# Dummy matmuls in pairs, the FFN's scales ahead of a reciprocal root, and a layer norm spread over the tiles

## The chip, the cores and the metric

The kernel runs on one core of a Trainium2 chip. The metric is device time in microseconds, median of three runs.

## What is computed

x has 1024 tokens of 256 features. A layer norm is followed by one of four experts, chosen by token id; then a second layer norm and an FFN whose inputs are rounded to 8 bits per token and whose weights are rounded to -1, 0 or 1. Cut to what matters:

```python
h = layernorm(x)
for e in range(4):                     # W = ctx_2048[e], 256x256, for gate, up and down alike
    g = silu(h @ W.T); u = h @ W.T
    out = where(expert_ids == e, (g * u) @ W.T, out)
x = x + out
h2 = layernorm(x)
# bit_linear(x, w, b): x rounded to max|x|/127 per token, w to {-1,0,1}*mean|w|
gate = silu(bit_linear(h2, gate_w, gate_b))     # 256 -> 1024
val = bit_linear(h2, val_w, val_b)
x = x + bit_linear(gate * val, out_w, out_b)    # 1024 -> 256
```

## The kernel before

The tokens are sorted by expert on the chip and gathered by POOL's indirect transfers into eight tiles of 128 tokens (x_sb). Tiles are worked in pairs b = 0 to 3. Almost all tiles hold one expert only. TensorE and VectorE read the expert numbers of the tiles and the numbers of the three edge tiles from memory into registers; on TensorE one dummy matmul (warm, 128x384, its result is not used) stands ahead of each such load.

There is no planner: each engine has one hand-written list, run in order, and waits on semaphores (the `@block` functions).

- First part, per pair: stats1, rstd (POOL, a power), norm (even tile on VectorE, odd one on ScalarE), transpose_h, copy_ht, product (with the expert's matrix), silu, make_gu, transpose_g, copy_gt, project, add_y. There are six entries: four pairs and two for the edge tiles. Between these, VectorE rounds the FFN's weights (quantise(i, c), 12 parts), with a sign map from ScalarE (find_side) and the mean from total_weights on TensorE and make_gamma on VectorE. scale_bias, POOL's split_bias and six transfers on SP bring the bias to bias_rows.
- Second layer norm, per pair: stats2_ (VectorE), make_rstd2 (POOL), norm2_even (VectorE), norm2_odd (ScalarE), find_scale (VectorE: the largest value, step_x and scale_x), round_h2 (ScalarE). coefficients(b) on POOL splits scale_x into three bf16 parts, so that the bias can be added by a matmul over coef_t, and makes deq. transpose_q(b) brings the pair's rounded values (qt_ps) and the parts (ct_ps) into PSUM bank 7, and copy_qt(b) copies both out on ScalarE, with one semaphore.
- Loop over the tiles j: gate_value(j, c) makes half c of gate and value (two banks each), gate_act on ScalarE, make_hid on VectorE (lines 783 to 789), the largest value (L798) and the scales (L803 to L813), rounding of hid on POOL (L411), transpose_hidden (L968), hid_t on ScalarE (L537), output (L979), finish (L794) and the scatter on POOL (L329). TensorE's order in pass j is gate_value(j+2, 0), transpose_hidden(j), gate_value(j+2, 1), output(j).

Stats of pairs 2 and 3 stand ahead of the loop. Their norms and scales stand in passes 0 and 1 on VectorE; POOL makes their coefficients in pass 1; ScalarE rounds all four tiles after pass 2's gate_act; TensorE transposes q in passes 1 and 2. The results of output(0) to output(2) all go to bank 6, as bank 7 holds qt_ps; later ones alternate. hidt_ps, of the hidden transposes, uses banks 0 and 1.

Of the kernel before, what the change touches and what calls it, by code (L numbers as in the profile page):

```python
# [15 lines left out]
P = 128  # L16
# [34 lines left out]
def build(nc, x, ids, consts, pairs16, eyes, ctx_t, gate_t, val_t, out_t, gate_b, val_b, out_b, out):  # L51
    with ExitStack() as stack:
# [118 lines left out]
        qt_ps = bank[7][:, 0:256].bitcast(F16).rearrange("p (j k t) -> p j k t", j=2, k=KD)  # L171
        ct_ps = bank[7][:, 256:384].bitcast(BF16).rearrange("p (j t) -> p j t", j=2)
# [59 lines left out]
        qt_made = sem("qt_made")  # L232
        gv_done = sem("gv_done")
# [26 lines left out]
        def o_ps(j):  # L260

            return o_banks[j % 2 if j >= 3 else 0]
# [46 lines left out]
        def _(pool):  # L309
# [30 lines left out]

            def make_x1b(t):
                pool.wait_ge(y_added, X1_READY[t // 2])
                pool.tensor_tensor(x1b[:, t, :], x_sb[:, t, :], out_b_sb[:, :], ALU.add).then_inc(x1b_made, 1)
# [55 lines left out]
            make_rstd2(1)  # L399
            pool.wait_ge(gamma_made, 6)  # L400
            pool.wait_ge(made, 10)
            coefficients(0)
            coefficients(1)
            make_rstd2(2)
            make_rstd2(3)
            make_x1b(0)
            make_x1b(1)
            for j in range(TILES):
                if j < LAST:
# [3 lines left out]
                if j == 1:  # L413
                    coefficients(2)
                    coefficients(3)
# [8 lines left out]
        def _(act):  # L424
# [36 lines left out]
            def norm_odd(b, rs, sh, ready, done):  # L461
                act.wait_ge(ready, b + 1)
                t = 2 * b + 1
# [3 lines left out]
            def norm1_odd(b):  # L467
                norm_odd(b, rstd, shift, shift_made, h_odd_made)

            def norm2_odd(b):  # L470
                norm_odd(b, rstd2, shift2, shift2_made, h2_odd_made)
# [6 lines left out]
            def copy_qt(b):  # L478
                act.wait_ge(qt_done, b + 1)
                act.activation(qt[:, pair(b), :, :].rearrange("p j k t -> p (j k t)"),  # L480
                               qt_ps.rearrange("p j k t -> p (j k t)"), ACT.Identity, bias=unlift[:, :])
                act.activation(flat(coef_t[:, pair(b), :]), flat(ct_ps), ACT.Copy).then_inc(qt_made, 1)
# [24 lines left out]
            silu(3)  # L507
            silu(4)
            find_side(2, 0)
# [7 lines left out]
            round_h2(1)  # L517
            norm2_odd(1)
            copy_qt(0)
# [3 lines left out]
            for j in range(TILES + 1):  # L523
                for c in range(CH):
# [7 lines left out]
                    if c == 0 and j >= 2:  # L532
# [6 lines left out]
                        if j in (3, 4):  # L539
                            copy_qt(j - 1)  # L540
                if j == 0:
                    copy_qt(1)
                if j == 1:
                    norm2_odd(2)
                    norm2_odd(3)
                if j == 2:
                    for t in range(4, TILES):
                        round_h2(t)
# [9 lines left out]
        def _(dve):  # L558
# [168 lines left out]
            stats1(2)  # L727
            make_gu(0)
            norm1_even(2)
            quantise(1, 0)  # L730
# [382 lines left out]
```

## Time and profile before

| | |
|---|---|
| median of 3 runs | 98.08 us (97.57 to 99.61) |
| profiled execution | 97.09 us, span 95.3 us |
| TensorE busy | 70.7 us (74%) |
| VectorE busy | 68.9 us (72%) |
| ScalarE busy | 53.2 us (56%) |
| POOL busy | 45.1 us (47%) |
| chain of waits, by engine | TensorE 45%, VectorE 22%, issue 14%, ScalarE 9% |

The span runs from the first to the last instruction; some time lies around it. A matmul's duration includes its way through the array, so a busy TensorE isn't one at its peak. The granted clock is shown as a part of 2.4 GHz. All times in the trace are counted from the start of the span.

### The profile page before, as it was taken

How to read it: one execution, taken by the hardware profiler on the slowest of the kernel's cores; microseconds unless marked ns; L12 is line 12 of the kernel's file. 1: busy time of each engine (PE TensorE's matmuls, PEld its weight loads, DVE VectorE, ACT ScalarE, POOL GpSimd, SP SyncE). 2: the span in 40 equal slices, each digit the busy share in tenths (PEclk: the TensorE clock that was granted, in tenths of full speed). 3: DMA queues.
4: the chain of work that ended last, by engine and by line, in shares of the span. 5: the costliest groups of instructions: out<-in, count | busy, mean ns of one | idle time of the engine just before them, and what ended most of it. 6: DMA issues, size and time to landing. Idle time of an engine off the chain costs nothing.

```text
span 95.3 us, 1425 instructions
## 1 busy us (share of the span) xinstructions
PE 70.7 (74%) x406; PEld 43.8 (46%) x410; DVE 68.9 (72%) x199; ACT 53.2 (56%) x82; POOL 45.1 (47%) x86
## 2 busy tenths in 40 slices
PE   0124778696989999995429880999999999994710
PEld 0112124483869998884212320525555454553600
DVE  0384795554485948887499999999667999799620
ACT  5044982445769559026464546359959547295500
POOL 7006778382020040020773766088846587762470
PEclk9999999999999999999996699759999999999999
DMA  2799499368600001000000000000010101011031
GB/s 49 199 392 363 107 194 387 77 83 275 249 7 0 0 0 7 3 0 0 0 3 3 0 7 0 0 0 0 3 55 0 60 2 55 0 55 55 0 110 55
DMA packets 3599, 6.81 MB, mean 71 GB/s; under 512 B 1672, under 2 KB 2056, under 8 KB 3592
## 3 DMA queue, kind: packets, MB, share of 16 engines
q1 hardware_dynamic: 2680, 4.53, 16.1%
q0 software_dynamic: 768, 2.10, 6.8%
q10 hardware_dynamic: 144, 0.10, 0.4%
q8 instruction: 3, 0.05, 0.2%
q14 instruction: 4, 0.03, 0.1%
HBM read 5.65 MB, written 1.05 MB: 70 GB/s over the span
## 4 chain that ended last, share of the span: by engine, by line
PE 45%; DVE 22%; issue 14%; ACT 9%; POOL 2%; DMA 2%; POOLq 1%; SPq 0%; DVEq 0%; ACTq 0%
PE bank L877 8%; PE bank L955 7%; PE bank L979 7%; PE bank L855 6%; PE bank L909 4%; ACT hid_t L537 4%; DVE hid L788 3%; PE bank L885 3%; PE bank L959 3%; DVE hid_max L798 3%; DVE x_sb L747 2%; DMA consts_sb<-table 2%; PE bank L865 2%; DVE stats L667 2%; PE bank L968 2%
## 5 line engine op out<-in xcount | busy, mean ns | idle before, releaser
L955 PE MATMUL bank<-w_q,qt 128*128 128x512 bf16 x60 | 17.3, 413 | 4.4 <-DVE hid L788 2.9
L530 ACT ACTIVATE gate_act<-bank,deq 128x512 f32<-128x512 f32 x16 | 11.0, 688 | 12.6 <-PE bank L959 11.3
L336 POOL TENSOR_TENSOR rstd<-var_eps,minus_half 128x2 f32<-128x2 f32 x8 | 6.0, 749 | 19.4 <-DVE var_eps L673 19.3
L788 DVE SCALAR_TENSOR_TENSOR hid<-bank,deq,gate_act 128x512 f32<-128x512 f32 x16 | 11.7, 745 | 2.5 <-ACT gate_act L530 2.5
L411 POOL TENSOR_SCALAR hid<-hid,scale_h 128x1024 f32<-128x1024 f32 x7 | 8.0, 1149 | 9.2 <-DVE scale_h L803 9.2
L322 POOL DMA_INDIRECT x_sb<-x,token_at x8 | 8.1, 1018 | 7.0 <-DVE token_at L624 5.1
L877 PE MATMUL bank<-ctx_sb,ht 128*128 x32 | 9.6, 451 | 1.7 <-ACT ht L430 1.7
L955 PEld LDWEIGHTS bank<-w_q,qt 128*128 128x128 bf16 x64 | 5.8, 103 | 9.8 <-DVE hid L788 3.4
L329 POOL DMA_INDIRECT out<-result,token_at x8 | 8.0, 999 | 4.3 <-DVE result L794 3.5
L798 DVE TENSOR_REDUCE hid_max<-hid 128x1 f32<-128x1024 f32 (+1 forms) x8 | 9.2, 1153 | 0.3
L582 DVE SCALAR_TENSOR_TENSOR w_q<-w_sb,neg_half,side 128x512 bf16<-128x512 f32 x12 | 8.6, 745 | 0.4 <-ACT side L458 0.4
L909 PE MATMUL bank<-ctx_sb,gt 128*128 x32 | 7.8, 387 | 1.3 <-ACT gt L446 1.3
L979 PE MATMUL bank<-w_q,hid_t 128*128 128x256 bf16 x56 | 7.4, 276 | 1.8 <-ACT hid_t L537 1.3
L877 PEld LDWEIGHTS bank<-ctx_sb,ht 128*128 128x128 f32 x32 | 6.9, 225 | 3.5 <-issue 2.4
L537 ACT ACTIVATE hid_t<-bank,unlift 128x1024 bf16<-128x1024 f16 x7 | 7.8, 1108 | 1.2 <-PE bank L968 1.2
L452 ACT ACTIVATE w_abs<-w_sb 128x1024 bf16<-128x1024 f32 x6 | 6.3, 1050 | 3.7 <-DMA w_sb<-gate_t 3.6
L458 ACT ACTIVATE side<-w_sb,half 128x1024 bf16<-128x1024 f32 x6 | 6.7, 1142 | 2.0 <-DVE inv_gamma L577 2.0
L667 DVE BATCH_NORM_STATS2 stats<-x_sb 128x6 f32<-128x256 f32 x16 | 6.1, 415 | 2.3 <-DMA x_sb<-x,token_at 2.3
L440 ACT ACTIVATE gu<-bank 128x512 f32<-128x512 f32 (+1 forms) x6 | 3.4, 561 | 7.3 <-PE bank L877 5.5
L855 PE MATMUL bank<-pairs_sb 128*128 128x384 f16 x13 | 6.3, 498 | 1.5 <-issue 1.4
L464 ACT ACTIVATE h<-x_sb,shift,rstd 128x256 f32<-128x256 f32 x8 | 4.6, 593 | 4.7 <-DVE shift L677 4.7
L979 PEld LDWEIGHTS bank<-w_q,hid_t 128*128 128x128 bf16 x56 | 5.0, 98 | 4.2 <-issue 3.0
(116 smaller groups left out, 132.1 us busy)
## 6 DMA issues: line engine op xcount, KB each, us to landing
w_sb<-gate_t SPq DMA_DIRECT2D x2, 512.0 KB, 4.6
w_sb<-val_t SPq DMA_DIRECT2D x2, 512.0 KB, 6.1
ctx_sb<-ctx_t SPq DMA_DIRECT2D x2, 512.0 KB, 5.1
w_sb<-out_t SPq DMA_DIRECT2D x2, 512.0 KB, 5.8
eyes_sb<-eyes SPq DMA_DIRECT2D x1, 128.0 KB, 4.9
x_sb<-x,token_at POOLq DMA_INDIRECT x8, 5.1
out_b_sb<-out_b SPq DMA_DIRECT2D x1, 128.0 KB, 4.1
out<-result,token_at POOLq DMA_INDIRECT x8, 2.6
```

What stands on the lines that cost most here:

```text
L322: pool.indirect_dma_start(out=x_sb[:, t, :], out_offset=None, in_=x[:, :], in_offset=bass.IndirectOffsetOnAxis(ap=token_at[:, t:t + 1], ax ...
L530: act.activation(gate_act[:, j % 2, c * 512:(c + 1) * 512], gv_ps[2 * c], ACT.Silu, scale=deq[:, j, 0:1]).then_inc(gate_made, 1)
L537: act.activation(hid_t[:, m % 2, :, :], hidt_ps[m % 2], ACT.Identity, bias=unlift[:, :]).then_inc(hidt_made, 1)
L582: dve.scalar_tensor_tensor(w_q[:, i, part], w_sb[:, i, part], neg_half[:, i:i + 1], side[:, i, part], ALU.is_lt, ALU.min).then_inc(w_q_mad ...
L667: dve.bn_stats(st[:, t, :], x_sb[:, t, :]).then_inc(chain, 1)
L788: dve.scalar_tensor_tensor(hid[:, j % 2, part], gv_ps[2 * c + 1], deq[:, j, 1:2], gate_act[:, j % 2, part], ALU.mult, ALU.mult).then_inc(h ...
L798: dve.tensor_reduce(to, hid[:, j % 2, part], AXIS_X, ALU.max, apply_absolute_value=True).then_inc(done, 1)
L855: pe.matmul(p_ps[0][:, 0:3 * P], ones16, pairs_sb[:, :], start=True, stop=True)
L877: last = pe.matmul(p_ps[n % 2][:, j * F:(j + 1) * F], ht[:, k, t, :], ctx_sb[:, expert[t], k, :], start=(k == 0), stop=(k == KD - 1))
L909: last = pe.matmul(y_ps[m % 2][:, s, :], gt[:, of % 2, (fb * 2 + s) * P:(fb * 2 + s + 1) * P], ctx_sb[:, expert[2 * of + s], fb, :], start ...
L955: pe.matmul(gv_ps[2 * c + i], qt[:, j, k, :], gate_val[i][:, k, c * 512:(c + 1) * 512], start=(k == 0), stop=False)
L979: last = pe.matmul(o_ps(j), hid_t[:, j % 2, k, :], w_out[:, k, :], start=(k == 0), stop=(k == KH - 1))
```

## The change

- TensorE: two dummies per register load instead of one, and new ones in six other places: two after transpose_h(0) and two, into bank 3, after transpose_h(1), four ahead of project(5), five ahead of gate_value(0, 0), eight, into bank 1, after gate_value(1, 1). total_weights(2) moves ahead of transpose_g(2).
- POOL: coefficients(0) moves ahead of the second pair's rstd2. rstd2 of pairs 2 and 3 moves into passes 0 and 1, with a new make_shift2 behind it; coefficients(2) and (3) go to passes 1 and 2.
- VectorE: make_gu(3) before scale_bias; the weight parts (quantise) and add_y(4), add_y(5) in another order; stats2_ of pairs 2 and 3 inside passes 0 and 1, between the two halves of hid; norm2_even of these pairs removed; find_scale(2) and (3) in passes 1 and 2.
- ScalarE: find_side(2, 0) ahead of silu(4); copy_qt(0) ahead of norm2_odd(1); both tiles of pairs 2 and 3 normed here (norm2_both), rounding and copy_qt spread over passes 2 to 5.
- qt_ps goes to banks 1 (pair 0) and 0, ct_ps to bank 0. qt and ct have semaphores of their own. Results of output now alternate between banks 6 and 7 from the start. transpose_q(2) and (3) come in passes 1 and 3, behind gate_value(j+2, 1). The gate matmuls wait for qt alone, and for ct and the bias only ahead of the bias matmuls.

```diff
         last_hidt_ps = [bank[1 + i][:, 0:256].bitcast(F16).rearrange("p (k t) -> p k t", k=KH // 2) for i in range(2)]
-        qt_ps = bank[7][:, 0:256].bitcast(F16).rearrange("p (j k t) -> p j k t", j=2, k=KD)
-        ct_ps = bank[7][:, 256:384].bitcast(BF16).rearrange("p (j t) -> p j t", j=2)
+        ct_ps = bank[0][:, 256:384].bitcast(BF16).rearrange("p (j t) -> p j t", j=2)
         o_banks = [bank[6][:, 0:D], bank[7][:, 0:D]]
...
         qt_made = sem("qt_made")
+        ct_done = sem("ct_done")
+        ct_made = sem("ct_made")
         gv_done = sem("gv_done")
...
         def o_ps(j):
-
-            return o_banks[j % 2 if j >= 3 else 0]
+            return o_banks[j % 2]
+
+        def qt_ps(b):
+
+            return bank[0 if b else 1][:, 0:256].bitcast(F16).rearrange("p (j k t) -> p j k t", j=2, k=KD)
...
+            def make_shift2(b):
+                pool.wait_ge(rstd2_made, b + 1)
+                for t in range(2 * b, 2 * b + 2):
+                    last = pool.tensor_scalar(shift2[:, t:t + 1], mean_var2[:, t, 0:1], rstd2[:, t:t + 1], -1.0,
+                                              ALU.mult, ALU.mult)
+                last.then_inc(shift2_made, 1)
+
             def make_x1b(t):
...
             make_rstd2(0)
-            make_rstd2(1)
             pool.wait_ge(gamma_made, 6)
...
             coefficients(0)
+            make_rstd2(1)
             coefficients(1)
-            make_rstd2(2)
-            make_rstd2(3)
             make_x1b(0)
...
             for j in range(TILES):
+                if j < 2:
+                    make_rstd2(2 + j)
+                    make_shift2(2 + j)
                 if j < LAST:
...
                                        ALU.mult, ALU.add).then_inc(hid_rounded, 1)
-                if j == 1:
-                    coefficients(2)
-                    coefficients(3)
+                if j in (1, 2):
+                    coefficients(1 + j)
                 if j < 6:
...
-            def norm_odd(b, rs, sh, ready, done):
-                act.wait_ge(ready, b + 1)
-                t = 2 * b + 1
+            def norm(t, rs, sh, ready, done):
+                act.wait_ge(ready, t // 2 + 1)
                 act.activation(h[:, t, :], x_sb[:, t, :], ACT.Identity, scale=rs[:, t:t + 1],
...
             def norm1_odd(b):
-                norm_odd(b, rstd, shift, shift_made, h_odd_made)
+                norm(2 * b + 1, rstd, shift, shift_made, h_odd_made)
             def norm2_odd(b):
-                norm_odd(b, rstd2, shift2, shift2_made, h2_odd_made)
+                norm(2 * b + 1, rstd2, shift2, shift2_made, h2_odd_made)
+
+            def norm2_both(b):
+                norm(2 * b, rstd2, shift2, shift2_made, h2_even_made)
+                norm2_odd(b)
...
             def copy_qt(b):
-                act.wait_ge(qt_done, b + 1)
+                if b == 0:
+                    act.wait_ge(qt_done, 1)
+                else:
+
+                    act.wait_ge(ct_done, b + 1)
                 act.activation(qt[:, pair(b), :, :].rearrange("p j k t -> p (j k t)"),
-                               qt_ps.rearrange("p j k t -> p (j k t)"), ACT.Identity, bias=unlift[:, :])
-                act.activation(flat(coef_t[:, pair(b), :]), flat(ct_ps), ACT.Copy).then_inc(qt_made, 1)
+                               qt_ps(b).rearrange("p j k t -> p (j k t)"), ACT.Identity,
+                               bias=unlift[:, :]).then_inc(qt_made, 1)
+                if b == 0:
+                    act.wait_ge(ct_done, 1)
+                act.activation(flat(coef_t[:, pair(b), :]), flat(ct_ps), ACT.Copy).then_inc(ct_made, 1)
...
             silu(3)
+            find_side(2, 0)
             silu(4)
-            find_side(2, 0)
             find_side(2, 1)
...
             round_h2(1)
+            copy_qt(0)
             norm2_odd(1)
-            copy_qt(0)
             round_h2(2)
...
                                        bias=unlift[:, :]).then_inc(hidt_made, 1)
-                        if j in (3, 4):
-                            copy_qt(j - 1)
                 if j == 0:
...
                 if j == 1:
-                    norm2_odd(2)
-                    norm2_odd(3)
+                    norm2_both(2)
                 if j == 2:
-                    for t in range(4, TILES):
-                        round_h2(t)
+                    round_h2(4)
+                    round_h2(5)
+                    norm2_both(3)
+                if j == 3:
+                    copy_qt(2)
+                    round_h2(6)
+                    round_h2(7)
+                if j == 5:
+                    copy_qt(3)
             act.wait_ge(scale_h_made, TILES)
...
             stats1(2)
+            quantise(1, 0)
             make_gu(0)
             norm1_even(2)
-            quantise(1, 0)
+            quantise(1, 1)
             stats1(3)
...
             norm1_even(3)
-            quantise(1, 1)
             edge = [dve.value_load(edge_tile[0:1, i:i + 1], min_val=0, max_val=TILES - 1) for i in range(E - 1)]
...
             make_gu(2)
-            scale_bias()
             make_gamma(2)
             make_gu(3)
+            scale_bias()
             make_gu(4)
+            quantise(2, 0)
             add_y(1)
-            quantise(2, 0)
             quantise(2, 1)
+            quantise(2, 2)
             add_y(2)
...
             stats2_(1)
+            add_y(4)
             norm2_even(1)
             find_scale(1)
-            add_y(4)
-            quantise(2, 2)
+            add_y(5)
             quantise(2, 3)
-            add_y(5)
-            stats2_(2)
-            stats2_(3)
...
                 make_hid(j, 0)
+                if j < 2:
+                    stats2_(2 + j)
                 make_hid(j, 1)
...
                 scales_h(j)
-                if j == 0:
-                    norm2_even(2)
-                    norm2_even(3)
-                if j == 1:
-                    find_scale(2)
-                    find_scale(3)
+                if j in (1, 2):
+                    find_scale(1 + j)
                 if j >= 2:
...
         def _(pe):
-            def warm(count):
+            def warm(count, to=2):
                 for _ in range(count):
-                    pe.matmul(p_ps[0][:, 0:3 * P], ones16, pairs_sb[:, :], start=True, stop=True)
+                    pe.matmul(bank[to][:, 0:3 * P], ones16, pairs_sb[:, :], start=True, stop=True)
...
                 else:
-                    pe.wait_ge(qt_made, b)
+                    pe.wait_ge(ct_made, b)
                 pe.wait_ge(h2_rounded, 2 * b + 2)
...
                     for k in range(KD):
-                        pe.transpose(qt_ps[:, j, k, :], h2_16[:, 2 * b + j, k * P:(k + 1) * P, 0], eye16)
+                        last = pe.transpose(qt_ps(b)[:, j, k, :], h2_16[:, 2 * b + j, k * P:(k + 1) * P, 0], eye16)
+                if b == 0:
+                    last.then_inc(qt_done, 1)
                 pe.wait_ge(coef_made, b + 1)
-                for j in range(2):
-                    last = pe.transpose(ct_ps[:, j, :], coef[:, 2 * b + j, :], eye_bf)
-                last.then_inc(qt_done, 1)
+                pe.transpose(ct_ps[:, 0, :], coef[:, 2 * b, :], eye_bf)
+                last = pe.transpose(ct_ps[:, 1, :], coef[:, 2 * b + 1, :], eye_bf)
+                last.then_inc(ct_done, 1)
...
                     pe.wait_ge(w_q_made, 8)
-                    pe.wait_ge(bias_placed, 16 * 6)
                 else:
...
                                   start=(k == 0), stop=False)
+                pe.wait_ge(ct_made, j // 2 + 1)
+                if j == 0:
+                    pe.wait_ge(bias_placed, 16 * 6)
                 for i in range(2):
...
                     pe.wait_ge(y_added, ADDED[-1])
-                else:
-                    pe.wait_ge(result_made, j if j < 3 else j - 1)
+                if j >= 2:
+                    pe.wait_ge(result_made, j - 1)
                 pe.wait_ge(hidt_made, j + 1)
...
             for t in range(TILES):
-                warm(1)
+                warm(2)
                 expert.append(pe.value_load(expert_of[0:1, t:t + 1], min_val=0, max_val=E - 1))
...
             for i in range(E - 1):
-                warm(1)
+                warm(2)
                 edge.append(pe.value_load(edge_tile[0:1, i:i + 1], min_val=0, max_val=TILES - 1))
...
             transpose_h(0)
+            warm(2)
             pe.wait_ge(ctx_in[0], 16)
...
             transpose_h(1)
+            warm(2, 3)
             product(1)
...
             product(3)
+            total_weights(2)
             transpose_g(2)
             product(4)
-            total_weights(2)
             project(1)
...
             transpose_g(5)
+            warm(4)
             project(5)
             transpose_q(0)
+            warm(5)
             gate_value(0, 0)
...
             gate_value(1, 1)
+            warm(8, 1)
             for j in range(LAST):
...
                 transpose_hidden(j)
-                if j in (1, 2):
-                    transpose_q(1 + j)
                 if j + 2 < TILES:
                     gate_value(j + 2, 1)
+                if j in (1, 3):
+                    transpose_q((j + 3) // 2)
                 output(j)
...
             for c in range(2):
```

## Rows read from the trace of the kernel before

**Rows 1.** The page: granted clock of TensorE in 40 slices; the chain by engine.
```profile
PEclk9999999999999999999996699759999999999999
...
PE 45%; DVE 22%; issue 14%; ACT 9%; POOL 2%; DMA 2%; POOLq 1%; SPq 0%; DVEq 0%; ACTq 0%
```

**Rows 2.** Stretches: length, busy PE, PEld, DVE, ACT, POOL, clock, DMA, GB/s.
```profile
52.00:54.00 2.00, 2.00 (x10) 0.66 (x8) 1.93 (x10) 0.69 (x1) 1.07 (x2) 0.50 0.01 4
```

**Rows 3.** TensorE by time, ramp: start us, length us, line, operation, [idle before].
```profile
14.58 0.80 PE L855 MATMUL bank<-pairs_sb 128*128 128x384 f16 x2
...
16.43 1.06 PE L865 MATMUL bank<-eyes_sb,h 128*128 128x128 f32 x4
18.38 3.78 PE L877 MATMUL bank<-ctx_sb,ht 128*128 x8 [0.88 <-ACT ht L430]
...
23.78 1.99 PE L877 MATMUL bank<-ctx_sb,ht 128*128 x8 [0.77 <-ACT ht L430]
```

**Rows 4.** Weight loads of TensorE in order of time, between two register loads.
```profile
14.82 0.10 PEld L855 LDWEIGHTS bank<-pairs_sb 128*128 128x128 f16 x1 [0.16 <-issue]
15.48 0.10 PEld L855 LDWEIGHTS bank<-pairs_sb 128*128 128x128 f16 x1 [0.56 <-issue]
```

**Rows 5.** The register loads, L1006: ns, minimum, median, maximum.
```profile
L1006 PEldq TENSOR_LOAD <-expert_of x8: 295/304/494, 8.5 to 13.4; - x8
```

**Rows 6.** VectorE in order of time, ramp.
```profile
25.99 0.76 DVE L667 BATCH_NORM_STATS2 stats<-x_sb 128x6 f32<-128x256 f32 x2 [1.42 <-DMA x_sb<-x,token_at]
...
34.82 0.16 DVE L568 TENSOR_REDUCE w_all<-bank 128x1 f32<-128x2 f32 x1 [1.39 <-PE bank L925]
```

**Rows 7.** ScalarE in order of time, silu 2.
```profile
31.70 0.59 ACT L440 ACTIVATE gu<-bank 128x512 f32<-128x512 f32 x1
```

**Rows 8.** POOL in order of time, coefficients(0), first and last of seven.
```profile
46.43 0.22 POOL L371 CAST coef<-scale_x 128x24 bf16<-128x24 f32 x1
...
47.81 0.22 POOL L383 CAST coef<-scale_r 128x8 bf16<-128x8 f32 x1
```

**Rows 9.** ScalarE in order of time, handover.
```profile
49.26 1.09 ACT L475 ACTIVATE h<-h,lift,scale_x 128x256 f32<-128x256 f32 x2
50.95 0.69 ACT L530 ACTIVATE gate_act<-bank,deq 128x512 f32<-128x512 f32 x1 [0.61 <-PE bank L959]
53.31 0.69 ACT L530 ACTIVATE gate_act<-bank,deq 128x512 f32<-128x512 f32 x1 [1.67 <-PE bank L959]
```

**Rows 10.** TensorE in order of time, gate and value matmuls.
```profile
49.73 0.81 PE L955 MATMUL bank<-w_q,qt 128*128 128x512 bf16 x3 [1.36 <-ACT coef_t L482]
...
50.84 1.89 PE L955 MATMUL bank<-w_q,qt 128*128 128x512 bf16 x4
...
59.54 1.04 PE L955 MATMUL bank<-w_q,qt 128*128 128x512 bf16 x4 [2.62 <-DVE hid L788]
...
77.73 1.03 PE L955 MATMUL bank<-w_q,qt 128*128 128x512 bf16 x4
...
81.83 1.03 PE L955 MATMUL bank<-w_q,qt 128*128 128x512 bf16 x4
```

**Rows 11.** VectorE in order of time, handover and first tiles.
```profile
44.48 0.17 DVE L705 RECIPROCAL scale_x<-step_x 128x2 f32<-128x2 f32 x1
...
51.33 0.74 DVE L667 BATCH_NORM_STATS2 stats<-x_sb 128x6 f32<-128x256 f32 x2
...
53.47 1.40 DVE L788 SCALAR_TENSOR_TENSOR hid<-bank,deq,gate_act 128x512 f32<-128x512 f32 x2
...
56.93 1.02 DVE L677 SCALAR_TENSOR_TENSOR shift<-mean_var,rstd 128x2 f32<-128x2 f32 x1
...
58.75 1.40 DVE L788 SCALAR_TENSOR_TENSOR hid<-bank,deq,gate_act 128x512 f32<-128x512 f32 x2
...
61.81 0.67 DVE L699 TENSOR_REDUCE h_max<-h 128x2 f32<-128x512 f32 x1
...
64.18 1.41 DVE L788 SCALAR_TENSOR_TENSOR hid<-bank,deq,gate_act 128x512 f32<-128x512 f32 x2
```

## The prediction, made before the kernel was run

> **What bounds the kernel now.** I read the page first. The chain of waits is TensorE for 45% of the span and VectorE for 22% [rows 1], and the granted clock dips near the middle [rows 1]. The table by stretches shows 0.50 of full speed, the lower level of 1.2 GHz, from 52 to 54 us [rows 2]. So I read each engine's list in order of time and followed three stages: the ramp (to 45 us), the handover to the FFN (45 to 59 us) and the loop over tiles. The profiled execution took 97.09 us for its span of 95.3; the runs shown have a median of 98.08. I work in span times, and subtract the difference from the median.
>
> **The ramp.** Up to 23 us TensorE runs at half rate by the durations, though the clock column still reads full there: four transposes take 1.06 us and eight expert matmuls 3.78, and the same matmuls 1.99 us from 23.78 on [rows 3]. The dummies run with gaps. Does a second one per register load cost time? Dummy weights load at 14.82 and 15.48, 0.66 us apart [rows 4], and before 14.82 TensorE's loader idled only 0.16 us although a 0.50 us dummy had just been put in: the load doesn't wait for the array to drain. The load itself (0.30 us, plus register work) runs on the sequencer [rows 5]. Two dummies back to back from 14.58 last 0.80 us together [rows 3], one alone 0.50, so the second adds 0.30 to 0.32; two of them occupy the array for 0.64 at most and fit under 0.66. I take 0; the other bound is 0.32 us for each of 11 loads, 3.5 us.
>
> With TensorE nearly full from 8.6 us, I expect it at the upper level when the first transposes come: product 0 saves 1.8 us, two sets of transposes 0.45 each less idle, so product 1 starts 2.1 us earlier. But this is given back. VectorE waits 1.42 us for the last gathered x tile at 25.99 [rows 6]; that transfer follows ids, gathers and POOL, none of which move. From it ScalarE works without a hole (norm of tile 7, a weight sum, gt, ht, a second sum) up to silu 2 at 31.70 [rows 7]. **Net of the ramp's clock: 0**, and the 3.5 us above would also mostly fall into this wait.
>
> Behind it total_weights(2) moves ahead of product 4, whose result VectorE awaited for 1.39 us until 34.82 [rows 6]; product 3 starts 0.4 us earlier; scale_bias and one quantise go into the gap. The project matmuls run almost without a break, so only the time at which they start counts. It can't come forward by the whole wait, as TensorE worked on products 3 and 4 in it: I take 0.35 us, what TensorE's queue had in front of product 3, between 0 and 1.39. scale_bias is 1.4 us later, then POOL's split, then SP's six bias transfers; they end near 42, needed at 47, so free. The wait for them is moved behind the first eight gate matmuls.
>
> **The handover.** POOL's coefficients(0) run from 46.43 to 48.03, 1.6 us [rows 8], after the second rstd, although VectorE had made scale_x(0) at 44.48 to 44.65 [rows 11]. Put first, they run 44.3 to 45.9. The second rstd moves to 46.0 and delays the second norm by 0.2 us, since copy_qt(0) also stands before norm2_odd(1) on ScalarE now. VectorE's add_y(4) comes before that norm, in the hole that waited for rstd, so gate_value(0,0) no longer waits for it. qt and the coefficients come at 46.4 and 46.75; five warm dummies (0.16 us each) end at 47.0, inside wait time. Then gate_value(0,0) and (0,1) take 1.2 us each at full clock, where now (0,0) starts at 49.73 and four matmuls of (0,1) take 1.89 us cold [rows 10]; they end near 49.4. The cover of the dummies is ScalarE, late next: round_h2(2) and (3), 1.09 us, stood behind copy_qt(0) at 49.26 [rows 9]; now they start at 48.65, and gate_act(0,0) and (0,1) at 49.7 and 50.35, instead of 50.95 and 53.31 [rows 9].
>
> VectorE: after the second scale at 48.6 come one add (0.8) and one quantise (0.66) where two adds, two quantises and four stats (2.14 us from 51.33 to 53.47, 1.07 a pair) stood [rows 11]. So hid(0,0) starts at 50.4 instead of 53.47, with one pair of stats (1.07) between it and hid(0,1).
>
> **The loop.** One tile of hid, maximum and scales takes 58.75 to 61.81, 3.06 us [rows 11]. Between tile 0 and 1 stand two norms now, 5.28 less 3.06 = 2.2 us, of which a 128x2 operation took 1.02 us beside POOL's rounding [rows 11]; they go to ScalarE as two more 0.6 us activations. hid(1,0) comes at 50.4+3.06+1.1 = 54.6, against 58.75. The eight dummies after gate_value(1,1) (52.9 to 54.1) end at 55.4, so they cost 0.1 at most if warm. gate_value(2,0) starts at 55.4 against 59.54 [rows 10]. Tile 1: 54.6+3.06+1.1 (stats)+1.3 (find_scale; a pair of them took 2.37 us, 61.81 to 64.18 [rows 11]) = 60.1 for hid(2,0); gate_value(3,0) at 60.8. Tile 2: 3.06+1.3+0.4 (finish) gives 64.9, gate_value(4,0) at 65.6. Moved ScalarE work (rounding, norms, qt) ends at 62.4 and 66.6, 2 us ahead of the VectorE operation that needs its gate_act. POOL adds two small shifts after each rstd, before scale_h is there: free.
>
> From there TensorE's own order is the period: 81.83 less 77.73 = 4.1 us a tile [rows 10], of which VectorE needs 3.5. Tile 3's pass has the last q transposes and copy_qt(3) ahead of the next gate: 4.35. gate_value(5,0) at 69.9, gate_value(6,0) at 74.25 against 77.73: **3.5 us saved**, and the tail is unchanged. The largest unknown is VectorE's stats beside POOL's rounding, not seen together: nothing, or 0.8 us each by the 1.02 us row [rows 11]. I take nothing, as the maxima already ran beside POOL unhindered, and keep up to 1.6 us for the range; the errors of my starts add 0.7 to either side. The wait of output(1) for result 0 (one bank instead of two) goes too; hid_t, later, hides it.
>
> The sum: 0 (loads) + 0 (ramp clock) - 0.35 (start of the project matmuls) - 0.9 (gate_act(0,0), by then 1.25 earlier) - 2.85 (hid(1,0), by then 4.1 earlier) + 0.6 (given back to TensorE's period and copy_qt(3)) = -3.5. In the profiled execution 93.6; from the median 98.08: **94.6**.
>
> **Where a page speaks against it.** Between gate_value(0,1) at 49.4 and gate_value(1,0) at 51.1 TensorE would have only six q and coefficient transposes. In this trace, eight hidden transposes and dense gate matmuls together at 59.54 to 64 still ended at full clock, so the row doesn't separate them. The Trainium skill (TensorE: Matmul & The Clock Gate, Part 4: PE-mode transpose) says that transposes do not count as busy for the clock as matmuls do; by it the handover may stay at the lower level, which is the next rival's time of 96.3 instead of 94.6.
>
> **Rivals.**
> - **One cold stretch remains** (from 50 to about 59 us). For: the clock was at 0.50 here, and TensorE still idles some 40% between 49.4 and 54. Against: the dummies and the missing hole from 45.9 to 49.7. Price: gate_value(1,1) ends at 56.1 instead of 54.1, eight dummies take 2.6 us instead of 1.3, gate_value(2,0) starts at 58.7, gate_value(3,0) near 62.6. That returns 1.8 us: 96.3.
> - **Slower: the loop's first two passes run at 1.2 GHz as well.** A cold pass needs 2.1 us more for gate and value (1.89 against 1.04 for four, and as much for the bias), 0.5 for transposes, 1.0 for output: 3.6 us, of which VectorE's longer passes hide some 1.2. Two passes on top of the previous rival: 96.3+4.8 = 101.1. It decides if the clock hasn't risen when gate_value(2,0) ends. Against it: in the trace the clock was back at 54 and at 64, with cold gate matmuls ahead of it each time.
> - **The gain is hidden**: ScalarE becomes the bound, as norm2_both, round_h2 and copy_qt stand before gate_act(3,0), hid_t(1) and gate_value(4,0) and (6,0). I gave it 2 us of slack; if stats and find_scale are blocked by POOL (1.6 us) and each hand-off costs another 0.5, some 0.9 us remain: 97.2.
> - **The dummies don't warm the ramp**: product 0 stays at 3.8 us. The time is still 94.6, as the x tile hides it; only the trace shows it.
> - **More than forecast**: VectorE's 3.5 us a tile holds instead of 4.1 in the last passes: 92.8.
>
> **How the numbers follow.** 94.6 has 0.57 (own range 93.4 to 95.8, cold or warm ramp together), one cold stretch 0.19, hidden gain 0.10, more 0.08, slower 0.06. Leaving out the slower case and half each of the ends gives 92.9 to 97.3. About 2% (96.1 and 100.0) is what a measurement can tell from no change. Below 96.1: 0.57+0.08 and 0.08 of the cold case = 0.73; above 100.0: 0.05; within: 0.22.
>
> **What would show it.** Right: register loads still 0.66 us apart; product 0 near 2.0 us; the last x tile still awaited near 26 and silu 2 at 31.7; clock at full between 46 and 60; coefficients(0) done near 46; gate_act(0,0) near 49.7; gate_value(2,0) near 55.4 and (6,0) near 74.3. Wrong: clock of 0.5 after 50 us, eight dummies lasting 2.6 us, small VectorE operations of a microsecond beside POOL, or ScalarE busy when hid_t(1) or gate_act(3,0) is due.

## The result, and the profile after

The changed kernel took 94.44 us (median of 4 runs, 93.42 to 94.75) beside 98.22 us for the kernel before (4 runs, 97.57 to 99.61): a ratio of 0.962 with an interval of 0.951 to 0.973, and 0.2 us from the forecast of 94.6. Here and below a median is of all runs of a kernel, while a ratio (to the kernel before, measured beside it) is of the fast runs alone, those within 1.5% of the kernel's fastest. Its profiled execution took 94.16 us for a span of 92.3, against 97.09 and 95.3. So the trace shows 2.9 us of gain where the sum had 3.5; the median agrees better because the profiled execution of before lay 1.1 us under its median and this one only 0.3 under. That 94.6 came within 0.2 us is therefore in part luck, and the steps have to be judged in the trace.

The page: busy TensorE, granted clock, and the chain by engine and by line (answers to [rows 1]).

```profile
PE 71.0 (77%) x438; PEld 43.3 (47%) x442; DVE 67.3 (73%) x195; ACT 54.2 (59%) x84; POOL 46.1 (50%) x90
...
PEclk9999999999999999999999999999999999999985
...
DVE 27%; PE 25%; DMA 16%; issue 10%; ACT 9%; POOL 6%; POOLq 1%; SPq 0%; DVEq 0%; ACTq 0%
```

The dip in the middle is gone, though TensorE has more to do (438 matmuls, 406 before). Its share of the chain went from 45% to 25%, and the DMA's from 2% to 16%: the ramp now hangs on a transfer.

TensorE in order of time; ramp, then FFN (answers to [rows 3, 10]).

```profile
16.20 0.60 PE L886 MATMUL bank<-eyes_sb,h 128*128 128x128 f32 x4
...
17.69 1.99 PE L898 MATMUL bank<-ctx_sb,ht 128*128 x8 [0.56 <-ACT ht L441]
...
21.37 1.99 PE L898 MATMUL bank<-ctx_sb,ht 128*128 x8 [0.45 <-ACT ht L441]
...
47.60 0.81 PE L977 MATMUL bank<-w_q,qt 128*128 128x512 bf16 x3
...
48.66 1.04 PE L977 MATMUL bank<-w_q,qt 128*128 128x512 bf16 x4
...
53.33 1.04 PE L977 MATMUL bank<-w_q,qt 128*128 128x512 bf16 x4 [0.37 <-DVE hid L811]
...
55.93 1.03 PE L977 MATMUL bank<-w_q,qt 128*128 128x512 bf16 x4
...
75.00 0.81 PE L977 MATMUL bank<-w_q,qt 128*128 128x512 bf16 x3 [0.35 <-DVE hid L811]
...
78.88 1.03 PE L977 MATMUL bank<-w_q,qt 128*128 128x512 bf16 x4
```

Product 0 takes 1.99 us instead of 3.78, and product 1 starts 2.4 us earlier. Four gate matmuls near 50 us take 1.04 us, not 1.89. gate_value(2, 0) comes at 55.93 (59.54 before). For gate_value(6, 0) the row of the changed kernel shows three of four matmuls: the record of the first is missing, and 75.00 is the start of the second. Its two bias matmuls, which are all there, start at 75.74, where the kernel before has 78.69. Where all four are recorded they stand 0.96 us behind the first matmul, so it started at 74.8, 2.95 us earlier than before.

VectorE in order of time (answers to [rows 6, 11]).

```profile
26.26 0.75 DVE L692 BATCH_NORM_STATS2 stats<-x_sb 128x6 f32<-128x256 f32 x2 [3.10 <-DMA x_sb<-x,token_at]
33.48 0.16 DVE L593 TENSOR_REDUCE w_all<-bank 128x1 f32<-128x2 f32 x1 [0.20 <-PE bank L946]
...
50.79 0.75 DVE L811 SCALAR_TENSOR_TENSOR hid<-bank,deq,gate_act 128x512 f32<-128x512 f32 x1 [0.28 <-ACT gate_act L551]
51.46 0.74 DVE L692 BATCH_NORM_STATS2 stats<-x_sb 128x6 f32<-128x256 f32 x2
...
54.95 0.74 DVE L811 SCALAR_TENSOR_TENSOR hid<-bank,deq,gate_act 128x512 f32<-128x512 f32 x1
55.60 0.74 DVE L692 BATCH_NORM_STATS2 stats<-x_sb 128x6 f32<-128x256 f32 x2
...
59.89 0.50 DVE L727 TENSOR_SCALAR step_x<-h_max 128x2 f32<-128x2 f32 x1
...
60.50 1.41 DVE L811 SCALAR_TENSOR_TENSOR hid<-bank,deq,gate_act 128x512 f32<-128x512 f32 x2
```

VectorE waits 3.10 us for the last two x tiles, 6 and 7 (1.42 before), until 26.26 (25.99 before): what TensorE gained in the ramp ends here. hid(1, 0) starts 3.80 us earlier than before.

When the x tiles land varies from execution to execution, and all that follows shifts with them. So I measure each trace also by one stretch that leaves this out: from the first stats of the second layer norm (VectorE) to the bias matmuls of gate_value(6, 0) (TensorE). In the kernel before it is 78.69 less 40.61, in the changed one 75.74 less 40.62:

```profile
40.61 0.75 DVE L667 BATCH_NORM_STATS2 stats<-x_sb 128x6 f32<-128x256 f32 x2
...
78.69 0.39 PE L959 MATMUL bank<-bias_rows,coef_t 32*128 32x512 bf16 x2
...
40.62 0.75 DVE L692 BATCH_NORM_STATS2 stats<-x_sb 128x6 f32<-128x256 f32 x2
...
75.74 0.39 PE L984 MATMUL bank<-bias_rows,coef_t 32*128 32x512 bf16 x2
```

| kernel | stretch starts, us | length, us |
|---|---|---|
| before | 40.61 | 38.08 |
| changed | 40.62 | 35.12 |
| 1, single dummies in the ramp | 40.51 | 35.12 |
| 2, no dummies in the middle | 40.77 | 35.13 |
| 3, second rstd first | 40.47 | 36.56 |
| 4, before with all dummies | 40.62 | 37.93 |
| 5, spread undone | 41.15 | 36.99 |
| 6, stats ahead | 40.74 | 36.95 |
| 7, stats ahead and 12 dummies | 40.15 | 35.39 |
| 8, q of pair 3 in pass 2 | 39.97 | 34.81 |
| 9, gather of tile 6 earlier | 39.99 | 35.10 |
| 9, out_w late | 38.92 | 35.12 |
| 10, gather and q | 39.96 | 34.80 |
| 10, all three | 38.66 | 34.82 |

The whole gain, 2.96 us, lies in this stretch. Behind it every kernel takes another 16.6 us, and three kernels that differ from the changed one only ahead of it (1 and both of 9) agree with it within 0.02 us.

### The profile page after: what moved, and what is told of

It is laid out like the page before. It is cut to its first block, busy times and chain, and to the rows that moved or that the text cites. A ratio compares the mean times of both kernels' runs of the same rounds, so it can differ in the third digit from the quotient of the medians.

```text
span 92.3 us, 1490 instructions
## 1 busy us (share of the span) xinstructions
PE 71.0 (77%) x438; PEld 43.3 (47%) x442; DVE 67.3 (73%) x195; ACT 54.2 (59%) x84; POOL 46.1 (50%) x90
## 3 DMA queue, kind: packets, MB, share of 16 engines
HBM read 5.65 MB, written 1.05 MB: 73 GB/s over the span
## 4 chain that ended last, share of the span: by engine, by line
DVE 27%; PE 25%; DMA 16%; issue 10%; ACT 9%; POOL 6%; POOLq 1%; SPq 0%; DVEq 0%; ACTq 0%
DMA x_sb<-x,token_at 14%; DVE hid L811 5%; ACT hid_t L558 5%; PE bank L977 5%; PE bank L1004 4%; PE bank L930 4%; DVE hid_max L821 4%; DVE stats L692 4%; POOL x_sb L326 3%; PE bank L906 3%; DMA consts_sb<-table 2%; DVE h_max L724 2%; PE bank L898 2%; PE bank L984 2%; DVE x_sb L778 2%
## 5 line engine op out<-in xcount | busy, mean ns | idle before, releaser
L977 PE MATMUL bank<-w_q,qt 128*128 128x512 bf16 x60 | 15.8, 380 | 2.5 <-DVE hid L811 2.3
L876 PE MATMUL bank<-pairs_sb 128*128 128x384 f16 x45 | 11.6, 399 | 0.3 <-issue 0.2
L474 ACT ACTIVATE h<-x_sb,shift,rstd 128x256 f32<-128x256 f32 x10 | 5.7, 593 | 6.4 <-DVE shift L702 6.4
L898 PE MATMUL bank<-ctx_sb,ht 128*128 x32 | 7.8, 386 | 1.0 <-ACT ht L441 1.0
L876 PEld LDWEIGHTS bank<-pairs_sb 128*128 128x128 f16 x45 | 4.2, 113 | 6.0 <-issue 5.2
L898 PEld LDWEIGHTS bank<-ctx_sb,ht 128*128 128x128 f32 x32 | 5.8, 190 | 2.4 <-issue 1.8
L930 PEld LDWEIGHTS bank<-ctx_sb,gt 128*128 128x128 f32 x32 | 5.8, 190 | 1.9 <-issue 0.7
```

What stands on the lines that cost most here:

```text
L876: pe.matmul(bank[to][:, 0:3 * P], ones16, pairs_sb[:, :], start=True, stop=True)
L898: last = pe.matmul(p_ps[n % 2][:, j * F:(j + 1) * F], ht[:, k, t, :], ctx_sb[:, expert[t], k, :], start=(k == 0), stop=(k == KD - 1))
L930: last = pe.matmul(y_ps[m % 2][:, s, :], gt[:, of % 2, (fb * 2 + s) * P:(fb * 2 + s + 1) * P], ctx_sb[:, expert[2 * of + s], fb, :], start ...
L977: pe.matmul(gv_ps[2 * c + i], qt[:, j, k, :], gate_val[i][:, k, c * 512:(c + 1) * 512], start=(k == 0), stop=False)
```

## The experiments

My theory: the gain comes from POOL's order and from the spread layer norm, the dummies of the ramp are hidden by the x tile, and the others serve only as insurance for the clock. The rival: the dummies carry the middle's clock and so most of the gain. Where no other is named, an experiment starts from the changed kernel.

**1. The ramp's dummies back to one per load.**

```diff
-                warm(2)        # at both register load loops
+                warm(1)
...
             transpose_h(0)
-            warm(2)
...
-            warm(2, 3)         # behind transpose_h(1)
```

> The changed kernel with one dummy per register load and none behind transpose_h(0) and (1), as before the change. Theory (the last x tile hides the ramp): product 0 is back at 3.8 us and product 1 starts near 23.8, but VectorE still waits for the x tile near 26, product 2 starts at 29.4 to 29.7 and the time is that of the changed kernel, 94.4 within 0.4. Rival (the ramp's clock counts): product 2 later by up to the 2.3 us that product 1 loses, 95.5 to 96.7.

Measured: 94.45 us, ratio 0.967 (0.962 to 0.972), span 92.2. Its TensorE and VectorE in order of time:

```profile
18.33 3.78 PE L898 MATMUL bank<-ctx_sb,ht 128*128 x8 [0.88 <-ACT ht L441]
...
26.05 0.43 DVE L692 BATCH_NORM_STATS2 stats<-x_sb 128x6 f32<-128x256 f32 x1 [0.87 <-DMA x_sb<-x,token_at]
```

Product 0 is cold again, VectorE's waits for the last two x tiles shrink to 1.1 us together (0.23 for tile 6, 0.87 for tile 7), and the time stays. So the extra dummies bring nothing in the ramp, and don't cost anything either.

**2. No dummies in the middle**: warm(4), warm(5) and warm(8, 1) left out.

> The changed kernel without the four dummies ahead of project(5), the five ahead of gate_value(0, 0) and the eight behind gate_value(1, 1). Theory A (the dummies hold the clock, as in the prediction's cold rival): the granted clock falls to 0.5 within 48 to 60 us and a gate pass takes 1.9 us for four matmuls, time 95.5 to 97. Theory B (the new order alone leaves no hole as long as the old one from 45.9 to 49.7, so the clock stays up anyway): clock 1.00 throughout, time 94.2 to 94.5, as the dummies themselves stood in waits.

Measured: 94.66 us, ratio 0.966 (0.960 to 0.972). Its stretches (columns as in [rows 2]):

```profile
46.00:50.00 4.00, 3.38 (x19) 1.17 (x18) 2.95 (x10) 2.27 (x5) 1.77 (x7) 1.00 0.00 0
50.00:54.00 4.00, 2.53 (x15) 1.03 (x16) 3.65 (x10) 3.15 (x6) 3.55 (x9) 1.00 0.03 8
54.00:58.00 4.00, 2.95 (x21) 1.14 (x20) 3.86 (x12) 2.36 (x5) 2.81 (x5) 1.00 0.00 0
```

The clock is full without them, the stretch is the same within 0.01 us, and the rival falls: in the new order the handover keeps its own clock.

**3. The second rstd ahead of coefficients(0) again.**

```diff
             make_rstd2(0)
+            make_rstd2(1)
...
             coefficients(0)
-            make_rstd2(1)
```

> The changed kernel with POOL's second rstd ahead of coefficients(0) again. Theory: coefficients(0) end near 48.3 instead of 46.4; copy_qt(0) waits for them and norm2_odd(1), find_scale(1), round_h2(2) and (3) stand behind it on ScalarE, so gate_act(0,0) comes 1.5 to 2 us later and the time is 95.9 to 96.4. Rival (POOL's order is hidden by something else): gate_act(0,0) within 0.5 us of 50.1, time 94.4 to 94.9.

Measured: 95.78 us, ratio 0.982 (0.976 to 0.987); 1.3 us more than experiment 1 beside it. ScalarE in order of time:

```profile
48.28 0.39 ACT L503 ACTIVATE coef_t<-bank 128x256 bf16<-128x256 bf16 x1 [1.40 <-PE bank L962]
...
51.38 1.24 ACT L551 ACTIVATE gate_act<-bank,deq 128x512 f32<-128x512 f32 x2
```

coef_t is late by 1.35 us (46.93 in the changed kernel) and gate_act by 1.29 (50.09). The stretch started 0.15 us earlier here, so counted from its start gate_act is 1.44 us late, and the stretch is longer by the same 1.44. The order of two POOL steps is a third of the whole gain by the medians, nearly half of it in the traces, and it arrives at the end undiminished. The time is just under the 95.9 expected.

**4. All dummies added to the kernel before.**

> The kernel before with all the new dummies and nothing else of the change. Theory (VectorE's order set the start of the loop, the dummies only fill waits): the cold stretches at 50 to 54 and 60 to 64 us vanish, but hid(1,0) stays near 58.7 us; the first pass, cold at 5.7 us, shortens to at most VectorE's 5.4, so 0 to 1.0 us faster than before. Rival (the clock was the main loss before): 2 us faster or more.

Measured: 97.25 us (12 runs) beside 98.19, ratio 0.994 (0.989 to 0.998). TensorE in order of time:

```profile
50.81 1.04 PE L955 MATMUL bank<-w_q,qt 128*128 128x512 bf16 x4
...
54.30 1.89 PE L955 MATMUL bank<-w_q,qt 128*128 128x512 bf16 x4 [1.69 <-DVE hid L788]
```

gate_value(0, 1) is warm now (1.04, not 1.89), and from 60 to 64 us the clock is full, but the other cold stretch didn't vanish as expected: it moved to 54 us, behind a wait of 1.69 us. hid(1, 0) stays at 58.77. VectorE's list, with four stats and two norms in it, is the same, and sets that time. The dummies alone give 0.6 us by the ratio, between 0.2 and 1.1 by its interval, and 0.15 us in the stretch. (The diff has new dummies in five places beside the register loads, not in six.)

**5. The spread undone**: stats, rstd, norms, scales, coefficients and q of pairs 2 and 3 at their places of before, in bank 7; dummies and POOL's order as changed.

> The changed kernel with the second layer norm of pairs 2 and 3 as before (stats ahead of the loop, both norms in pass 0 and both find_scale in pass 1 on VectorE, coefficients both in pass 1, q transposes in passes 1 and 2 in bank 7 with output 0 to 2 in one bank); dummies, POOL's first order and all else stay. Theory: VectorE's two norms (2.2 us, slowed beside POOL) come back on the path to hid(2,0) and one more stats pair ahead of hid(0,0), less the 0.65 us that copy_qt(3) costs in pass 3: 1.2 to 2.0 us slower than the changed kernel, 95.6 to 96.4. Rival (the order of the first passes is absorbed by TensorE's later period): within 0.5 of 94.4.

Measured: 96.37 us, ratio 0.986 (0.979 to 0.993). hid(0, 0) starts at 53.10, hid(1, 0) at 58.38, and four gate matmuls at 55.34 take 1.89 us. The spread is worth about 1.9 us (by the ratios 0.986 against 0.962 to 0.967; 1.87 in the stretch). That isn't VectorE's work alone: both stats pairs stand ahead of hid(0, 0) here, TensorE idles 1.88 us for it until 53.90, and the cold matmuls come behind that wait. The next two experiments take this apart.

**6. Only the stats of pairs 2 and 3 ahead of the loop again.**

```diff
             quantise(2, 3)
+            stats2_(2)
+            stats2_(3)
...
                 make_hid(j, 0)
-                if j < 2:
-                    stats2_(2 + j)
                 make_hid(j, 1)
```

> The changed kernel with both stats pairs ahead of the loop again, the norms still spread and on ScalarE. VectorE's work up to hid(2,0) is the same, only in another order. Theory (VectorE's sum sets hid(2,0)): hid(0,0) 2.2 us later, hid(2,0) within 0.3 us of 60.5, time within 0.4 of 94.4. Rival (the early start of hid(0,0) is what counts): gate_value(2,0) and the end 1 us later or more, 95.4.

Measured: 96.51 us (94.87 to 97.95), ratio 0.978 (0.966 to 0.990); span 94.3, 2.0 above the changed kernel, and the stretch 1.83 longer. I had expected little, as VectorE's sum is the same. The theory falls. Stretches:

```profile
50.00:53.70 3.70, 0.80 (x8) 0.35 (x6) 3.63 (x13) 2.42 (x5) 3.45 (x9) 1.00 0.01 4
54.00:56.00 2.00, 2.00 (x7) 0.45 (x6) 1.90 (x5) 0.14 (x1) 0.00 (x0) 0.53 0.00 0
```

TensorE and VectorE of the same run in order of time:

```profile
53.74 1.54 PE L977 MATMUL bank<-w_q,qt 128*128 128x512 bf16 x4 [2.12 <-DVE hid L813]
...
58.71 0.75 DVE L813 SCALAR_TENSOR_TENSOR hid<-bank,deq,gate_act 128x512 f32<-128x512 f32 x1 [1.39 <-ACT gate_act L551]
```

Two pairs of stats ahead of hid(0, 0) hold its first half until 52.93. It frees the banks for gate_value(1, ·), so TensorE stands for 2.12 us, with 0.80 us busy in 3.70. Then the clock falls to 0.53, gate_act is late, and VectorE waits 0.49 and 1.39 us for its two halves. In the changed kernel the same stretch has 2.41 us busy and a full clock afterwards. Is it the clock, or merely the later hid?

**7. The same, with twelve dummies ahead of gate_value(1, 0).**

```diff
             transpose_q(1)
+            warm(12, 1)
             gate_value(1, 0)
```

> Both stats pairs ahead of the loop, as in the run before it of that kind (96.5), with 12 more dummies into bank 1 between transpose_q(1) and gate_value(1, 0), where that run's TensorE had nothing to do from about 51.6 to 53.7 us. Theory A (that hole lowered the clock, and the cold gate matmuls made VectorE wait 1.9 us for gate_act(1,0) and (1,1)): clock 1.00 throughout, those waits under 0.3 us, hid(2,0) near 60.5 to 61, time 94.3 to 95.0. Theory B (it is the later hid(0,0) itself, whatever the clock): the time stays at 96.0 to 96.5.

Measured: 94.26 us, ratio 0.964 (0.957 to 0.971). The same stretch:

```profile
50.00:53.70 3.70, 3.04 (x21) 1.58 (x20) 3.63 (x13) 1.83 (x4) 3.04 (x8) 1.00 0.01 2
```

TensorE and VectorE in order of time:

```profile
53.15 1.04 PE L977 MATMUL bank<-w_q,qt 128*128 128x512 bf16 x4 [0.17 <-DVE hid L813]
...
56.55 0.75 DVE L813 SCALAR_TENSOR_TENSOR hid<-bank,deq,gate_act 128x512 f32<-128x512 f32 x1 [0.40 <-ACT gate_act L551]
```

By the medians that is 2.2 us less than experiment 6, but 0.6 of it lies ahead of the stretch in the two traces, and the intervals of the two ratios touch. The stretch shows it clean: 12 dummies in that hole take it from 36.95 to 35.39 us, 1.56 of the 1.83 lost, with VectorE's order as in experiment 6, and VectorE's waits for gate_act go from 1.88 to 0.40 us. The other 0.27 us is the order itself. So the stats between the halves of hid pay mostly by keeping TensorE busy, and dummies pay where there is a hole whose cold matmuls the next engine has to wait for.

**8. q of pair 3 in pass 2, by way of bank 1**, its copy behind pass 4's gate_act; transpose_hidden(3) waits for that copy.

```diff
-                if j in (1, 3):
-                    transpose_q((j + 3) // 2)
+                if j in (1, 2):
+                    transpose_q(j + 1)
```

> The changed kernel with the q transposes of pair 3 in pass 2 into bank 1 (and copy_qt(3) after pass 4's gate_act), and a wait for that copy ahead of transpose_hidden(3). In the changed kernel gate_value(6,0) starts at 75.00, 4.75 us after gate_value(5,0), waiting for copy_qt(3). Theory: that pass takes TensorE's 4.1 us again, pass 2 grows by 0.1 to 0.3, so 0.3 to 0.6 us faster, 93.8 to 94.1. Rival: ScalarE or VectorE is next in line anyway, no change.

Measured: 93.39 us, ratio 0.960 (0.952 to 0.967). From gate_value(5, 0) to (6, 0) it is 4.31 us (69.72 to 74.03) where the changed kernel has 4.75 (both counted to the second matmul of gate_value(6, 0), whose first record is missing in both; the passes are 4.1 and 4.5). That pass gains 0.4 us, the stretch 0.31. The 1.05 us between the medians is more than that: this trace's stretch starts 0.65 us earlier, though nothing ahead of it was changed, and the intervals of the ratios overlap.

**9. What holds the last x tile.** First the gather of tile 6 ahead of POOL's second rstd:

```diff
-            make_rstd(1, var_eps, rstd, var_ready, rstd_made)
             gather(6)
+            make_rstd(1, var_eps, rstd, var_ready, rstd_made)
```

> The changed kernel with the gather of x tile 6 issued ahead of the second rstd, in a hole of 1.4 us on POOL (16.7 to 18.1), so tile 7's gather goes out 1.2 us earlier. Theory (everything from 26 us on hangs on that tile): its stats start near 25.0 instead of 26.26 and the end comes 1.0 to 1.3 us earlier, 93.2. Rival (the transfer is held by the 1 MB of out_w in the same queues, not by its issue): stats start within 0.3 us of 26.2, time 94.4.

Measured: 93.24 us, ratio 0.947 (0.940 to 0.953). Its profiled execution (93.64 us) was one of its longer ones, and there the gathers are issued 2.0 and 1.2 us earlier. The stats of tile 6 start at 22.84, but those of tile 7 at 25.98, only 0.3 us earlier, and the stretch starts at 39.99, no earlier than in traces with the old order of gathers (39.97 to 41.15). Something else held the transfer. Then SP's load of out_w, 1 MB, behind all gathers:

```diff
-            sp.wait_ge(x_in[5], 16)
+            sp.wait_ge(x_in[7], 16)
             load_weights(2, 0)
```

> The changed kernel with the two transfers of out_w (1 MB) started after x tile 7 has landed, not after tile 5. Theory (they share the DMA engines with the gathers of tiles 6 and 7 and hold those up): tile 7 lands near 23.5 instead of 26.2 and product 2 starts 2 us earlier, but ScalarE's sums of out_w wait for it until about 29.5, so the end gains 0 to 1.5 us: 93.0 to 94.4. Rival (tile 7 is late by its issue at 20.3 alone): it still lands near 26, and the sums come later: 94.4 to 95.5.

Measured: 93.44 us, ratio 0.958 (0.952 to 0.964), and 0.8 us less than experiment 7 beside it, where the intervals overlap. VectorE and ScalarE in order of time:

```profile
23.23 0.75 DVE L692 BATCH_NORM_STATS2 stats<-x_sb 128x6 f32<-128x256 f32 x2
...
27.22 1.06 ACT L463 ACTIVATE w_abs<-w_sb 128x1024 bf16<-128x1024 f32 x1 [1.23 <-DMA w_sb<-out_t]
```

The tile is there 3.0 us earlier and awaited no more, with the gathers where they were: out_w's traffic had held it. Of the 3.0 us, 1.70 reach the start of the stretch and the end of this trace (span 90.6), and about 1 the median; now the weight sum waits for out_w.

**10. Together**: the earlier gather and q of pair 3; then these two with out_w late.

> The changed kernel with tile 6's gather ahead of the second rstd and q of pair 3 in pass 2. Theory: the two gains lie in different stages and add up, 1.2 and 1.0 us by their runs: 92.2 to 92.6.

> As the one before, and out_w started after x tile 7. If out_w's transfer holds tile 7 up beside its issue: tile 7 lands by 22.5 to 24, and 91 to 92. If not, or if ScalarE's sums then wait longer for out_w than is gained: 92.4 to 93.5.

Measured: 93.30 us, ratio 0.944 (0.935 to 0.954), and 92.11 us, ratio 0.945 (0.939 to 0.952). The first missed its 92.2 to 92.6, as its price for q of pair 3 was wrong: 1.0 us was the difference of two medians, and the stretch had shown 0.31. That 0.31 is there again (34.80), and with out_w late the stretch starts 1.96 us earlier than in the changed kernel and is 0.30 shorter, together 2.3 us; the span is 2.2 us shorter (90.1). So in the traces the gains do add, while the ratios of all three kernels with the earlier gather are the same (0.944 to 0.947). The last has the lowest median of all, 2.3 us below the changed kernel's, and its interval lies below the changed kernel's nearest relatives of the same comparison (experiment 7: 0.957 to 0.971). It beats both kernels. Why the gather alone does so much, while its trace shows the tile only 0.3 us earlier, is open: no trace of one of its shorter executions was taken. One reading, not shown: in its profiled execution the gather of tile 7 and out_w are issued at the same moment (19.10 and 19.11 us), its six times lie in two groups (92.0 to 92.8 and 93.6 to 94.0), and with out_w held back all six lie between 91.8 and 93.1, so which transfer gets ahead may differ from execution to execution.

## Why the prediction was right, and where not

| | forecast | measured |
|---|---|---|
| register loads apart | 0.66 | 0.66 |
| product 0 lasts | near 2.0 | 1.99 |
| silu 2 | 31.7 | 31.97 |
| gate_value(0, 0) | 47.0 | 47.4 |
| gate_act(0, 0) | 49.7 | 50.09 |
| hid(0, 0) | 50.4 | 50.79 |
| hid(1, 0) | 54.6 | 54.95 |
| gate_value(2, 0) | 55.4 | 55.93 |
| gate_value(6, 0) | 74.25 | 74.8 |

For the first and the last gate_value the record of the first matmul is missing; their times are worked out from the bias matmuls at 48.34 and 75.74. Every step from the handover on came 0.3 to 0.6 us later than forecast.

- **Register loads, 0: right.** Two dummies fit under each load; experiment 1 shows the same time for one.
- **Clock of the ramp, net 0: right**, by experiment 1. Experiment 9 adds why the tile lands when it does, which the prediction took as fixed: out_w's megabyte on SP's queue.
- **Start of the project matmuls, -0.35: wrong.** It was 0. VectorE's wait for the sum of weights went from 1.39 to 0.20 us, but add_y(1) starts at 36.66 (36.65 before), and the stats of the second norm at 40.62 (40.61). The prediction took a shorter queue ahead of product 3 for an earlier end; the last x tile, 0.27 us later in this execution, and silu 2 behind it set it. make_gu(2) works on what silu 2 wrote, from 32.61 us for 0.68, and TensorE's transpose of it starts at 33.34 (33.16 before); by 36.46 both kernels are level again (36.45 before).
- **POOL's order, -0.9: right in size** (50.95 to 50.09), as the net of two effects. Experiment 3 prices the order at 1.44 us: with the old one gate_act(0, 0) would start 0.57 us later than before. That 0.57 is the price of ScalarE's new order, in which norm2_odd(1) stands behind both copies: the second scale_x starts at 48.90, 0.56 us later than before, where the prediction allowed 0.2. The later x tile has no part in it, as both kernels start the second norm at the same time (40.62 and 40.61).
- **The spread, -2.85 to hid(1, 0): right in size** (-2.94), **incomplete in mechanism.** That VectorE's queue sets hid(1, 0) is borne out: with the dummies and the old queue (experiment 4) it doesn't move. But experiments 6 and 7 show that the place of the stats also keeps TensorE's clock, worth 1.56 us by itself: the step counted as mere order was the one that excluded the cold rival. The moved norms show next to no gain of their own: undoing the whole spread lengthens the stretch by 1.87 us, undoing the stats alone by 1.83, and 0.3 us is what the spread pays for the late q of pair 3 (experiment 8). What the spread is worth where the clock doesn't fall was not run.
- **The price of VectorE beside POOL: right.** Stats last 0.74 us with and without POOL's rounding; step_x took 0.50 us instead of 0.17, which the 2.37 us taken for a pair of find_scale already held.
- **Given back, +0.6: mis-sized, it was 0.85.** From hid(1, 0), 3.80 us earlier, to gate_value(6, 0), 2.95 earlier, 0.85 went. Pass 3, with the last q transposes, takes 4.5 us, not 4.35; experiment 8 takes 0.4 of it back by moving them.

With these the sum is 0 - 0.87 - 2.94 + 0.85 = -2.96 us, where the prediction had -3.5.

The rivals. **One cold stretch** had the right consequence but hung on the wrong thing: it would come with a hole on TensorE, as in experiments 5 and 6 (96.4 and 96.5 us against the 96.3 worked out; 1.87 and 1.83 us in the stretch against 1.8), and not with missing dummies. From 49.95 to 51.60 the changed kernel has mostly transposes of q and of coefficients on TensorE, 0.73 us busy, and the clock stays at full:

```profile
49.95:51.60 1.65, 0.73 (x8) 0.36 (x7) 1.37 (x3) 1.45 (x4) 1.50 (x5) 1.00 0.04 10
```

The rule of the Trainium skill (TensorE: Matmul & The Clock Gate, Part 4: PE-mode transpose), that transposes don't count as busy in the same way, did not decide here; the fall in experiment 6 agrees with it, but 2.9 us of plain idleness in 3.70 explain that fall as well, and no run separates the two. **Hidden gain** was not seen: ScalarE makes VectorE wait 0.28 us ahead of hid(0, 0) and POOL's rounding costs what was priced. **Slower** would have needed cold matmuls from gate_value(2, 0) on; in experiments 5 and 6, too, its matmuls take 1.03 us.

## What to carry to other kernels

Dummies pay where TensorE would stand and the matmuls behind the hole are awaited, so list its holes in the order as it will be, not as it was: here VectorE's stats moved behind the first half of hid closed the hole, and twelve dummies in it did nearly the same, while 17 elsewhere did nothing. In the kernel before, dummies filled one hole for 0.15 us, as VectorE's queue set the time. A clock gained ahead of a transfer is worth nothing until the transfer comes earlier: see what else is moving on the queues at that time before the issue of the gather is tuned. On POOL, put first what the next engine's queue waits for; two steps exchanged were worth 1.3 to 1.4 us. And compare traces from a point behind the last transfer that varies: here the same code started its second norm anywhere within 1.2 us, more than most of the effects sought.

## What the runs showed of the hardware

- A 1 MB load on SP's queue held a 128 KB indirect gather of POOL by about 3 us (stats at 26.26 against 23.23), with the gather issued 1.2 us behind it.
- A register load on TensorE's sequencer takes 0.66 us with its arithmetic, and matmuls that were queued ahead of it go on beside it: two dummies per load cost no more than one.
- In the ramp the granted clock reads 1.00 throughout, while a dummy lasts 0.50 to 0.53 us up to 13.5 us and 0.32 from about there on in the changed kernel: the durations have to be read, not the clock column alone.
- After 3.70 us with 0.80 us of work in them, the following matmuls ran at the lower level for the most part (1.54 and 1.89 us for four; experiment 6); with 2.41 us of work in the same 3.70 us they ran at the full one. In experiment 5 the first four behind the hole still took 1.04 us and only the next four 1.89.
